# The next but one batch's audio context, loaded in three parts spread over the pairs of the cross-attention loop

### What does this kernel compute?

```python
# x: (16, 64, 256), ctx: (16, 1601, 256), 16 heads of 64; xn = layernorm(x)
q = heads(xn @ Wq)
k, v = heads(ctx[:, :77] @ Wk), heads(ctx[:, :77] @ Wv)
sim = einsum('bihd,bjhd->bhij', q, k) * SCALE
dist = clip(arange(77)[None, :] - arange(64)[:, None], -16, 16) + 16
sim = sim + einsum('bihd,ijd->bhij', q, rel_k[dist]) * SCALE
attn = softmax(sim)
out = einsum('bhij,bjhd->bihd', attn, v) + einsum('bhij,ijd->bihd', attn, rel_v[dist])

def stream(W_k, W_v, c):
    a = softmax(einsum('bihd,bjhd->bhij', q, heads(c @ W_k)) * SCALE)
    return einsum('bhij,bjhd->bihd', a, heads(c @ W_v))

out = out + stream(Wk_ip, Wv_ip, ctx[:, 77:93]) * (tanh(alpha) + 1)
out = out + stream(Wk_ap, Wv_ap, ctx[:, 93:]) * (tanh(beta) + 1)
x = x + out.reshape(16, 64, 1024) @ Wo + bo
# self-attention and experts follow
```

### What was edited?

The load of the context of batch b + 2 was issued at once in the sixth pair (p = 5) of batch b, when all six pieces of batch b + 1 were split: 11 whole chunks in one DMA of 1408 KB and the tail of 100 rows in another of 100 KB. It is now issued in three parts: chunks 0 to 3 (512 KB) in the third pair (p = 2), chunks 4 to 7 (512 KB) in the fifth (p = 4), and chunks 8 to 10 with the tail (384 and 100 KB) in the seventh (p = 6). Each waits only for the two pieces that hold its chunks, and each stands last in its pair: behind the loads of keys and queries at p = 2, behind `store_probs(b, 0)` at p = 4, and behind `load_probs(b, 1)` at p = 6. A batch now adds 64 to `nat_loaded` instead of 32, and ScalarE waits for all four DMAs before it splits the first piece. The first two contexts are loaded in the same parts, without waits between them.

```diff
--- before.py
+++ after.py
@@ -444,12 +444,22 @@
         self.loaded = m.sem("nat_loaded")
         self.ctx = ctx.rearrange("b j d -> (b j d)")
 
-    def load(self, sp, at, tail_at):
-        sp.dma_start(self.nat[:, 0:NCH - 1, :], self.ctx[bass.ds(at, (NCH - 1) * P * D)].rearrange("(p c d) -> p c d", p=P, d=D)).then_inc(self.loaded, 16)
-        sp.dma_start(self.nat[0:TAIL, NCH - 1, :], self.ctx[bass.ds(tail_at, TAIL * D)].rearrange("(p d) -> p d", p=TAIL)).then_inc(self.loaded, 16)
+    THIRDS = (slice(0, 4), slice(4, 8), slice(8, NCH - 1))
+
+    def load_third(self, sp, b, n):
+        at, c = b * CTX * D + TI * D, self.THIRDS[n]
+        rows = self.ctx[bass.ds(at, (NCH - 1) * P * D)].rearrange("(p c d) -> p c d", p=P, d=D)
+        sp.dma_start(self.nat[:, c, :], rows[:, c, :]).then_inc(self.loaded, 16)
+        if n == 2:
+            tail = self.ctx[bass.ds(at + (NCH - 1) * P * D, TAIL * D)].rearrange("(p d) -> p d", p=TAIL)
+            sp.dma_start(self.nat[0:TAIL, NCH - 1, :], tail).then_inc(self.loaded, 16)
+
+    def load(self, sp, b):
+        for n in range(3):
+            self.load_third(sp, b, n)
 
     def load_first(self, sp):
-        self.load(sp, TI * D, TI * D + (NCH - 1) * P * D)
+        self.load(sp, 0)
 
 
 class RelativeTables:
@@ -675,7 +685,6 @@
 
         V_ROW, KT_ROW = 2 * INNER, 2 * PAIRS * TI
         V_IMG = B * TXT * V_ROW
-        NAT0 = TI * D
         def store_scores(b, half):
 
             sp.wait_ge(ext_ready, 2 * (2 * b + half + 1))
@@ -731,18 +740,15 @@
         load_kt(0)
         load_v(0, V_IMG)
         sp.wait_ge(csplit_lo, NPREP)
-        context.load(sp, NAT0 + CTX * D, NAT0 + (CTX + MAIN) * D)
+        context.load(sp, 1)
         turn_prob(0)
         turn_prob(1)
 
         def body(b, parity, left):
 
-            nat_at = (b * (CTX * D) + (NAT0 + 2 * CTX * D))
-            nat_tail_at = (b * (CTX * D) + (NAT0 + 2 * CTX * D + MAIN * D))
             kt_at = (b * (P * KT_ROW) + P * KT_ROW)
             vt_at = b * (TXT * V_ROW)
             vi_at = b * (IMG * V_ROW) + V_IMG
-            prepared = (b + 2) * NPREP
             for p in range(PAIRS):
                 r = b * 8 + p
                 if r + 2 < LAST:
@@ -769,11 +775,12 @@
                 elif p == 5:
                     load_probs(b, 0)
                     store_probs(b, 1)
-                    if left > 1:
-                        sp.wait_ge(csplit_lo, prepared)
-                        context.load(sp, nat_at, nat_tail_at)
                 elif p == 6:
                     load_probs(b, 1)
+                if p in (2, 4, 6) and left > 1:
+                    third = p // 2 - 1
+                    sp.wait_ge(csplit_lo, (b + 1) * NPREP + 2 * third + 2)
+                    context.load_third(sp, b + 2, third)
 
         batches(sp, body)
 
@@ -1036,7 +1043,7 @@
             act.wait_ge(fold_ready, count)
             split_hi(act, qf[0][:, :, p, :], by_k(bank), SA / (SA * SW)).then_inc(fold_hi, 1)
 
-        act.wait_ge(nat_loaded, 32)
+        act.wait_ge(nat_loaded, 64)
         act.wait_ge(ctx_pad_zeroed, 4)
         for j in range(NPREP):
             ctx_hi(j, 0)
@@ -1070,7 +1077,7 @@
                 turned, target, pieces = pieces_at(r + 1)
                 for j in pieces:
                     if j == 0:
-                        act.wait_ge(nat_loaded, (target + 1) * 32)
+                        act.wait_ge(nat_loaded, (target + 1) * 64)
                     ctx_hi(j, turned)
                 if p in MAX_AT:
                     half = MAX_AT.index(p)
```

### Where does the old version spend its time?

The page is one execution under the profiler, slowest core; times in us unless marked ns, Lnnn a source line. Parts: engine busy times, 40 slices in busy tenths (PEclk is TensorE's granted clock), DMA queues, the critical chain, the costliest instruction groups (busy, mean ns, idle before and its releaser), DMA issues. The chain is left out here.

```text
span 1784.9 us, 32891 instructions
## 1 busy us (share of the span) xinstructions
PE 1602.3 (90%) x13085; PEld 1119.4 (63%) x13085; DVE 1020.3 (57%) x2370; ACT 777.5 (44%) x1322; POOL 687.3 (39%) x613
## 2 busy tenths in 40 slices
PE   0993899999999999999999999999999858889997
PEld 0652567677777777677676767777777644553544
DVE  2553355655655555565565556555554456855886
ACT  1842444444444444444444444444444322444432
POOL 0303353543535444353534445353444415410232
PEclk7995899999999999999999999999999978987999
DMA  4386697877879778798977889787886510020110
GB/s 125 147 249 171 146 177 125 169 147 146 163 141 182 139 146 152 141 164 151 180 131 145 158 146 166 142 177 130 154 158 119 86 45 13 2 72 18 54 36 24
DMA packets 631296, 229.23 MB, mean 128 GB/s; under 512 B 594617, under 2 KB 617349, under 8 KB 628839
## 3 DMA queue, kind: packets, MB, share of 16 engines
q1 hardware_dynamic: 631143, 227.12, 63.2%
HBM read 68.63 MB, written 32.58 MB: 57 GB/s over the span
## 5 line engine op out<-in xcount | busy, mean ns | idle before, releaser
L797 POOL TENSOR_TENSOR prob_l<-prob,prob_h 128x768 f16<-128x768 f32 (+1 forms) x256 | 408.6, 1618 | 663.0 <-ACT prob_h L1024 663.0
L51 PE MATMUL U_bank<-ctx_h,probT_h 128*128 128x256 f16 (+1 forms) x1536 | 420.0, 273 | 0.4 <-DMA probT_l<-prob_l 0.4
L53 PE MATMUL U_bank<-ctx_h,probT_l 128*128 128x256 f16 (+1 forms) x1536 | 419.5, 273 | 0.0
L52 PE MATMUL U_bank<-ctx_l,probT_h 128*128 128x256 f16 (+1 forms) x1536 | 419.4, 273 | 0.0
L1086 DVE TENSOR_REDUCE maxes<-S 128x1 f32<-128x512 f32 (+1 forms) x384 | 261.8, 682 | 217.7 <-PE S L53 217.4
L51 PE MATMUL S<-ctxT_h,q_fold_h 128*128 128x512 f16 (+2 forms) x1024 | 327.2, 329 | 23.2 <-ACT prob L1016 10.3
L52 PE MATMUL S<-ctxT_l,q_fold_h 128*128 128x512 f16 (+2 forms) x1024 | 336.2, 328 | 0.0
L1016 ACT ACTIVATE prob<-S,negmax 128x1508 f32<-128x1508 f32 x128 | 193.7, 1513 | 318.8 <-DVE negmax L1091 318.6
L53 PE MATMUL S<-ctxT_h,q_fold_l 128*128 128x512 f16 (+2 forms) x1024 | 316.3, 328 | 0.0
L1024 ACT ACTIVATE prob_h<-prob 128x768 f16<-128x768 f32 (+1 forms) x256 | 198.4, 829 | 0.2
L53 PEld LDWEIGHTS U_bank<-ctx_h,probT_l 128*128 128x128 f16 (+1 forms) x1536 | 150.2, 98 | 18.2
(11 more groups left out here) (353 smaller groups left out, 3063.8 us busy)
## 6 DMA issues: line engine op xcount, KB each, us to landing
ctx_nat<-in_ctx SPq DMA_DIRECT2D x16, 1408.0 KB
skew_score_scratch<-rel_ext SPq DMA_DIRECT2D x32, 280.0 KB, 2.7
expert_f<-in_w SPq DMA_DIRECT2D x24, 256.0 KB, 3.5
kt_scratch<-KT SPq DMA_DIRECT2D x4, 1488.0 KB, 11.7
KT_b<-kt_scratch SPq DMA_DIRECT2D x16, 372.0 KB, 3.8
v_scratch<-v_out SPq DMA_DIRECT2D x11, 512.0 KB, 4.6
V_b<-v_scratch SPq DMA_DIRECT2D x16, 308.0 KB
rel_q<-skew_score_scratch SPq DMA_DIRECT2D x64, 77.0 KB, 2.4
```

The lines of the kernel that those rows point to most:

```text
L51: pe.matmul(out, lh, rh, start=first, stop=False)
L52: pe.matmul(out, lh, rl, start=False, stop=False)
L53: return pe.matmul(out, ll, rh, start=False, stop=last)
L797: pool.tensor_tensor(lo[:, c], prob[:, c], hi[:, c], ALU.subtract).then_inc(psplit_lo, 1)
```

### How fast was the old version?

| | |
|---|---|
| median of 3 executions | 1781.53 us (1777.4 to 1781.9) |
| the profiled execution | 1786.75 us, span 1784.9 us |
| mean granted TensorE clock | 0.946 |
| TensorE busy | 1602.3 us, 90% |
| VectorE busy | 1020.3 us, 57% |
| ScalarE busy | 777.5 us, 44% |
| GpSimd busy | 687.3 us, 39% |
| DMA | 229.23 MB, mean 128 GB/s |
| `ctx_nat` from the context | 16 issues of 1408 KB and 16 of 100 KB |

### What did the forecast say?

The prediction took TensorE to bound the cross-attention stage. It summed -23 us (wait), -6 us (clock) and +4 us (part two) to -25 us, from 1781.5 to 1757 us, 8 in 10 between 1738 and 1780 us.

### What happened to the run time?

Change in run time: +1.2%.

| | before | after |
|---|---|---|
| median | 1781.72 us (1777.4 to 1782.28) | 1801.43 us (1797.72 to 1806.53) |
| profiled execution, span | 1784.9 us | 1799.9 us |
| TensorE busy | 1602.3 us | 1605.8 us |
| mean granted clock of 200 to 1400 us | 0.99 | 0.98 |

The ratio after to before is 1.0118, 95% interval 1.0088 to 1.0147: the kernel became 1.2% slower, where 1.4% faster was forecast. In the changed kernel line 920 of before, the text transposes, is line 927 (926 in the kernels of the experiments), and the `ctx_nat` loads stand at lines 452 and 455.

A forecast was written before the change was run, and what follows sets the result against it.

The forecast's parts named there:

- which transfer makes the wait in the eighth pair: Text transposes, eighth pair: the 1.5 MB load delays the second bucket loads, so TensorE waits, up to 2.8 us a batch.
- the term for it, 23 us: Text transposes: bucket loads leave some 3 us earlier, removing 23 us of the 30.4 us wait; about 7 us stays.
- the term for part two, 4 us: First bucket loads, with part two queued ahead: 4 us lost in all, since TensorE hardly waits for them today.
- the clock: TensorE's eighth-pair matmuls: lowered clock in about half the batches, 0.9 us each, at most 12 us, 6 us counted as gain.
- The strongest other way: First bucket loads and ScalarE's last part each 2 us late: 4 us lost per batch against 2.2 gained, 1807 us; slower 0.08.

The follow-up runs named there:

- part two alone: Changed kernel with part one moved to the seventh pair beside part three, part two left in the fifth: 1781.87 us, ratio 0.9974 to the kernel before.

### Why was the prediction wrong?

**What was forecast.** 1757 us, 1.4% faster. The load of 1.5 MB stood in the DMA queue ahead of the second half's bucket loads (the skewed text probabilities that TensorE turns in the eighth pair), and TensorE waited for them, 23.8 us in 14 batches. The forecast took 23 us for the end of this wait and 6 us for a clock that is lowered less often, and gave back 4 us for part two. The kernel became 1.2% slower, 1801.4 us against 1781.7 us.

**The main cause.** The change puts parts one (chunks 0 to 3, issued in the third pair) and two (chunks 4 to 7, in the fifth) of the load ahead of the first half's bucket loads, which are wanted one pair earlier, in the seventh, and whose time to spare was as small. TensorE's wait there went from 6.6 to 35.0 us, which eats up the 23.8 us that went away in the eighth pair. With part two moved behind all bucket loads and part one left where it was the wait in the seventh pair was 10.1 us and the time 1768 us, 1.0% faster than before; with all three parts there it was 7.5 us and 1752 us, 2.0% faster. So of the 3.2% between that order and the changed kernel, part two in the fifth pair makes 1.8% and part one in the third 1.0%, and what is left lies within the intervals. Part two takes the gain away: with part one moved back and part two in the fifth pair the kernel took 1782 us, 0.9974 of the kernel before. Part one on top of it makes the loss.

**Right: which transfer makes the wait in the eighth pair.** In every form that was run with nothing of the load left in the sixth pair, the changed kernel too, the wait in the eighth pair was 0. That the term for it, 23 us, comes close to the 23.8 us that went away is luck: the forecast put all 30.4 us of waits at the text transposes into the eighth pair, where 6.6 us of them were in the seventh, and it kept 7 us, of which nothing stayed.

**Wrong: the term for part two, 4 us, measured 28 us.** The forecast reasoned that TensorE hardly waits in the seventh pair today, 0.3 us at most in a batch, so that little would come. The wait was larger than that, 6.6 us in 7 of 14 batches and up to 1.4 us in one, and a wait near zero is no sign of time to spare. The trace of the kernel before had the number:

```profile
721.59 1.57 SPq L706 DMA_DIRECT2D tprob<-skew_prob_scratch  x2
724.80 0.63 PE L920 MATMUL M<-ident,tprob 128*126 128x128 f32 x4
```

The first half's bucket loads leave at 721.59 and TensorE uses their data at 724.80, 3.2 us later, while they take 2.6 us to land and leave in two pieces. TensorE shows no idle time there, and yet it starts 0.1 us after the second piece has landed. Half a MB in front moved them by more than that was worth: the mean slack, the time between their issue and the moment TensorE is ready for them, fell from 3.2 to 0.8 us, and 2.4 us in each of 14 batches is 34 us, close to the 28 us by which the wait grew. In time, part two in the fifth pair cost the 1.8% named above, some 32 us with what the clock lost by it, where 4 us were counted. Meanwhile the change made slack in the eighth pair that nothing used, 7.7 us instead of 2.0.

How the delay comes about is in the queue. All of these DMAs are issued by SyncE, one behind the other, and the transposes right behind a large load take longer to issue. In one batch of the changed kernel the probability transpose just ahead of the first bucket loads took 3.04 us to issue, with all parts moved behind the bucket loads its counterpart took 1.43 us:

```profile
706.68 1.43 SPq L726 DMA_TRANSPOSE probT_l<-prob_l  x1
708.16 1.55 SPq L715 DMA_DIRECT2D tprob<-skew_prob_scratch  x2
```

So it is throughout: the mean of this transpose's issue over 14 batches was 3.1 to 3.2 us in the three kernels with part two in the fifth pair, and 1.5 to 1.8 us in the five without.

The Trainium skill, page "DMA: Bandwidth & Descriptors", section "Queues, rings and completion order", says that the DMAs of one issuing engine run on rings of its own and that each DMA engine takes descriptors in ring order. The traces agree for the transposes: in the kernel before, the one right behind the 1.5 MB landed 9.5 us after its issue, where the median of these transposes is 4.1 us. The bucket loads show no such wait of their own. They took 2.6 us (before) and 2.4 us (after) from issue to landing, so what they lost they lost before they were issued.

**Missed: part one.** No term of the sum stood for it. It goes out in the third pair behind the loads of keys and queries, and TensorE then waits for transposes of context and probabilities. These waits went from 0.4 us before to 12.8 us. They are there in each of the three kernels with part one in the third pair (12.8, 10.9 and 10.6 us), and without it they were 1.2 us at most.

**Wrong in sign: the clock.** The forecast counted 6 us gained, for a clock that is lowered less often. Each lowered stretch, at 1.2 GHz instead of 2.4, stands at an idle gap of TensorE, of 1.9 to 2.8 us before and 1.9 to 3.8 us after, though some gaps as long have none. The loop had 8 of the stretches before and 11 after, 27 and 38 us in all by the record of the clock, of which up to half is lost, 14 and 19 us. The 6 us rested on the gaps going away, and they did not. With all parts behind the bucket loads there was none between 200 and 1370 us, and that was worth about 13 us, twice what was counted, as follows.

**The sum.** Between 200 and 1400 us TensorE waited 54.0 us instead of 40.7: 4.6 us more at the text transposes, 12.4 us more for the DMA transposes, 3.7 us less ahead of the scores. What the clock costs is seen when the waits are taken off one stretch of work, here from the first text transposes to those of the eighth pair of the fifteenth batch (from the timelines, one profiled execution each):

| | stretch | waits | stretch less waits | times the clock was lowered |
|---|---|---|---|---|
| before | 1093.4 us | 38.6 us | 1054.8 us | 7 |
| changed kernel | 1106.9 us | 49.3 us | 1057.6 us | 10 |
| all parts behind the bucket loads | 1056.5 us | 15.2 us | 1041.3 us | 0 |

In the other five forms what is left is 1043.1 and 1044.0 us with the clock never lowered, 1048.3 and 1049.7 us with four times, 1050.3 us with six. So one lowered stretch costs 1.2 to 1.7 us (an estimate, worked out from these eight figures). Of the 13.5 us that the changed kernel is longer here, 10.7 us are waits and 2.8 us the rest, with the clock lowered three times more. Of the 36.9 us that the order with all parts late is shorter, 23.4 us are waits and 13.5 us the rest, with the clock never lowered. How often the clock is lowered may differ from one execution to the next.

**The strongest other way.** It was named as part two delaying the first bucket loads by 2 us and part three being 2 us late for ScalarE, 1807 us. The first half of this is what happened, with a mean of 2.4 us. The second did not: in the changed kernel ScalarE never waited for the load. Even with the whole load issued in the seventh pair it waited 8.1 us in all, and no wait of TensorE that could come of it is left in the list. That 1807 us is near the measured 1801 us is therefore in part luck: the waits for the DMA transposes, which it did not have, stand in the place of those of ScalarE.

**Ruled out.** The cut into four DMAs with shorter rows: with all three parts in the place of the old load the ratio was 0.9989 (0.9961 to 1.0018). The new waits for the split, too: in the changed kernel SyncE waited ahead of the loads once, for 0.6 us.

### What carries over to other kernels?

Before a transfer is moved, list every small load that will then stand behind it, and take for each the time between its issue and the moment its reader is ready, less its time to landing; a reader that does not wait today may have no time to spare, and one that starts at the moment at which its load lands has none. Moving a large transfer behind the last urgent load of the cycle was worth 2.0% here, spreading it over the cycle lost 1.2%. Of the places tried here the best was behind the last urgent load, where the queue has least to do until the data is wanted, even though the reader of the large transfer then waits a little.

### What did the runs show of the hardware that was not expected?

- Cutting a load of 1408 KB with rows of 11 KB for each partition into 512, 512 and 384 KB with rows of 4 and 3 KB changed nothing that can be measured (ratio 0.9989, 0.9961 to 1.0018).
- 512 KB in the queue in front of two transposes and two small loads moved the small loads by about 2 us against their reader (mean slack 3.2 to 1.2 us with part two alone and 0.8 us with both).
- DMA transposes took longer to issue right behind a large load: 3.04 us against 1.43 us for the one ahead of the first bucket loads, 4.03 us right behind the 1.5 MB. So the issuing engine itself was held up, and with it all that it had to issue later.
- Idle gaps of TensorE of about 2 to 3 us cost more than their own length: in the kernels before and after most, not all, came with a stretch of lowered clock, and each such stretch cost 1.2 to 1.7 us on top (an estimate from the stretches less their waits), some 10 to 14 us in the kernel before.
